# Two-layer tower: the 16-head attention's first batch prepared two steps sooner, its leading score fills placed between the last feed-forward products

## What was changed

T0 and T1 of the first batch of the 16-head attention (step 16, HEADS_FIRST) move behind the down products of step 13, and its q0, q1, k0, k1, v0, v1 each behind one up product of step 14. The second batch's (SECOND) T, q and k, and all 21 leading score fills, move into step 15: a fill behind each up product, a fill behind each of T0 to k1, and the rest behind each 12 down products. The layer norms of both batches come one step sooner each. The normed rows of both batches lie in oT and the first batch's transposed rows in the buffer of group 0, so group 0 is filled once v1 has been computed. The rows of ones for group 3 are still sent when step 15's last product is done. The loads of the next stage's weights during the attention come some quads later.

```diff
+SECOND = HEADS_FIRST + 1
+EARLY = ["q0", "q1", "k0", "k1", "v0", "v1"]
+SOON = ["T0", "T1", "q0", "q1", "k0", "k1"]
...
-QUAD_SPLITS = {1: 11, 3: 12, 5: 13, 7: 14}
+QUAD_SPLITS = {3: 11, 5: 12, 7: 13, 9: 14}
+CHUNK_AT = {2: 0, 3: 1, 4: 2, 6: 3}
...
+        def xT_at(u, kk, cols):
+
+            return [groups[0][:, y, kk, cols] for y in range(2)] if u == HEADS_FIRST else xT_of(u % 2, kk, cols)
+
+        def xn_at(u):
+
+            return xn_own if u in (HEADS_FIRST, SECOND) else xn[:, u % 2, :, :]
...
             sync.wait_ge(odd_cleared, 2)
-            for x in range(2):
-                ones_out(x)
+            ones_out(1)
             stack_out(HEADS_FIRST)
+            filled(sync, (HEADS_FIRST, "v1"))
+            ones_out(0)
             for t in range(2):
                 group_read(t)
             sync.wait_ge(hid_split, hidden_before(HEADS_FIRST))
             ones_out(2)
             group_read(2)
+            least_out(0)
+            stack_out(SECOND)
             filled(sync, (HEADS_FIRST - 1, "z1"))
             ones_out(3)
             group_read(3)
-            least_out(0)
-            stack_out(HEADS_FIRST + 1)
...
# TensorE
                 elif s == "heads":
-                    if not same_last(u):
-                        for i in range(LEAD):
-                            fill(None, i)
-                            if i in LEAD_AT:
-                                project(u + 1, (u + 1, LEAD_AT[i]))
-                            if i == LEAST_AT:
-                                heads_key((u, "m0"))
...
-                        if u == HEADS_FIRST - 1 and m in (5, 6):
-                            project(u + 1, (u + 1, f"T{m - 5}"))
-                    nxt = prep_keys(u + 1)
+                        if u == HEADS_FIRST - 2 and m < len(EARLY):
+                            project(HEADS_FIRST, (HEADS_FIRST, EARLY[m]))
+                        if u == HEADS_FIRST - 1:
+                            fill(None, m)
                     if u == HEADS_FIRST - 1:
-                        for key in nxt[2:6]:
-                            project(u + 1, key)
+                        for x, k in enumerate(SOON):
+                            project(SECOND, (SECOND, k))
+                            fill(None, KF + x)
+                        heads_key((HEADS_FIRST, "m0"))
...
-                        ins.then_inc(ring_full, 1)
...
+                                if m == KF - 1 and t == 1:
+                                    ins.then_inc(ring_full, 1)
+                                i = KF + len(SOON) + 4 * x + 2 * t + m // 4
+                                if u == HEADS_FIRST - 1 and m % 4 == 3 and i < LEAD:
+                                    fill(None, i)
+                        if u == HEADS_FIRST - 3 and x:
+                            project(HEADS_FIRST, (HEADS_FIRST, "T0"))
+                            project(HEADS_FIRST, (HEADS_FIRST, "T1"))
...
# VectorE
-                    if m in (4, 6) and u == 4 * B - 2:
-                        norm_part(u + 2, m // 2 - 2)
-                    if m in (6, 7) and u == HEADS_FIRST - 1:
-                        take(u + 1, (u + 1, f"T{m - 6}"))
+                    if m in (4, 6) and u == HEADS_FIRST - 3:
+                        norm_part(HEADS_FIRST, m // 2 - 2)
+                    if 1 <= m <= 4 and u == HEADS_FIRST - 2:
+                        take(HEADS_FIRST, (HEADS_FIRST, EARLY[m - 1]))
+                    if m == 6 and u == HEADS_FIRST - 2:
+                        norm_part(SECOND, 0)
+                    if u == HEADS_FIRST - 1:
+                        scores_least(m)
                 low(KF - 1)
                 if u == HEADS_FIRST - 1:
...
+                    for x, k in enumerate(SOON):
+                        take(SECOND, (SECOND, k))
+                        scores_least(KF + x)
+                    least_low((HEADS_FIRST, "m0"))
+                    done = KF + len(SOON)
+                    for x, upto in ((0, LEAD - 3), (1, LEAD)):
+                        for i in range(done, upto):
+                            scores_least(i)
+                        residual(u, "xn", [x])
+                        done = upto
                     return
...
+                early = {HEADS_FIRST - 3: (HEADS_FIRST, (2, 3), (4,), (5,)), HEADS_FIRST - 2: (SECOND, (1, 2, 3), (4,), (5,))}
+                ahead, before_it, between, after_it = early.get(u, (0, (), (), ()))
+                for n in before_it:
+                    norm_part(ahead, n)
                 residual(u, "xn", [0])
                 for key in prep_keys(u + 1)[:2]:
                     take(u + 1, key)
+                for n in between:
+                    norm_part(ahead, n)
                 residual(u, "xn", [1])
+                for n in after_it:
+                    norm_part(ahead, n)
+                if u == HEADS_FIRST - 3:
+                    take(HEADS_FIRST, (HEADS_FIRST, "T0"))
+                    take(HEADS_FIRST, (HEADS_FIRST, "T1"))
```

More of the change, by code:

```diff
@@ L65, in norm_order @@
         out[u], out[u + 1] = out[u + 1], out[u]
+    out[4 * B - 1], out[4 * B] = out[4 * B], out[4 * B - 1]
     return out
@@ L132 @@
 AHEAD_AT = {(2, 1): "T0", (2, 3): "T1", (2, 8): "q0", (2, 10): "q1", (3, 0): "k0", (3, 2): "k1"}
-LEAD_AT = {2: "T0", 3: "T1", 6: "q0", 8: "q1", 10: "k0", 12: "k1"}
-LEAST_AT = 13
+SECOND = HEADS_FIRST + 1
+EARLY = ["q0", "q1", "k0", "k1", "v0", "v1"]
+SOON = ["T0", "T1", "q0", "q1", "k0", "k1"]
 def quad_of(t):
@@ L195, in step_keys @@
         inside = [key for c in range(QUADS) for f in range(FILLS) for key in fill_keys(u, c, f)]
-        lead = [] if same_last(u) else [(u + 1, LEAD_AT[i]) for i in sorted(LEAD_AT)] + own("m0")
-        return lead + inside + ([] if same_next(u) else own("n3", "y0", "y1", "z0", "z1"))
+        return inside + ([] if same_next(u) else own("n3", "y0", "y1", "z0", "z1"))
+    if u == HEADS_FIRST - 3:
+        return own(*[f"up{m}" for m in range(KF)]) + own("z0") + nxt + own("z1") + [(HEADS_FIRST, "T0"), (HEADS_FIRST, "T1")]
+    if u == HEADS_FIRST - 2:
+        ups = [key for m in range(KF) for key in own(f"up{m}") + ([(HEADS_FIRST, EARLY[m])] if m < len(EARLY) else [])]
+        return ups + own("z0") + nxt + own("z1")
     if u == HEADS_FIRST - 1:
-        return own(*[f"up{m}" for m in range(6)]) + nxt[:1] + own("up6") + nxt[1:2] + own("up7") + nxt[2:6] + own("z0", "z1") + nxt[6:]
+        return own(*[f"up{m}" for m in range(KF)]) + [(SECOND, k) for k in SOON] + [(HEADS_FIRST, "m0")] + own("z0", "z1")
     if s == "mlp":
@@ L260, in xn_count @@
 def xn_count(u):
-    return NORM_ORDER.index(u) - 3 * B + 1
+    return B + 1 + sum(x >= 4 * B for x in NORM_ORDER[:NORM_ORDER.index(u)])
 Y_FIRST = 5
@@ L368, in tower_kernel @@
         relu = probT[:, 0, :, :]
+        xn_own = oT[:, :, :].rearrange("p k t -> p (k t)").rearrange("p (t d) -> p t d", t=TT)
         pos = spare[:, :, :, :].rearrange("p a k t -> p (a k t)")[:, 0:TT * D].rearrange("p (t d) -> p t d", t=TT)
@@ L594, in load_chunk @@
                 if c == LATE:
-                    sync.wait_ge(xn_dve, B + 2)
+                    sync.wait_ge(xn_dve, xn_count(SECOND + 1))
                 dst = raw_slot(c)
@@ L701, in _ @@
                     stack_out(u + 2)
-                if t in (0, 1, 2, 4):
-                    load_chunk(LATE + min(t, 3))
+                if t in CHUNK_AT:
+                    load_chunk(LATE + CHUNK_AT[t])
             for c in range(LATE + 4, len(CHUNKS)):
@@ L934, in project @@
                     for t in range(TT):
-                        ins = pe.transpose(bank[:, t * P:(t + 1) * P], xn[:, p, t, c * P:(c + 1) * P], ident[:, :])
+                        ins = pe.transpose(bank[:, t * P:(t + 1) * P], xn_at(u)[:, t, c * P:(c + 1) * P], ident[:, :])
                     ins.then_inc(ring_full, 1)
@@ L949, in project @@
                     c0 = "qk".index(k[0]) * D + int(k[1]) * P
-                    split_chain(bank[:, :], [(both(heads_w, kk, slice(c0, c0 + P)), xT_of(p, kk, slice(0, T)))
+                    split_chain(bank[:, :], [(both(heads_w, kk, slice(c0, c0 + P)), xT_at(u, kk, slice(0, T)))
                                              for kk in range(KD)]).then_inc(ring_full, 1)
@@ L964, in project @@
                         ins = split_chain(bank[:, t * D:(t + 1) * D],
-                                          [(xT_of(p, kk, slice(tt * P, (tt + 1) * P)), both(w, kk, slice(c0, c0 + D)))
+                                          [(xT_at(u, kk, slice(tt * P, (tt + 1) * P)), both(w, kk, slice(c0, c0 + D)))
                                            for kk in range(KD)])
@@ L1274, in _ @@
                                              m == 0 and y + z == 0, m == KF - 1 and y == 1)
-                        ins.then_inc(ring_full, 1)
[L1276 to L1279, removed]
+                                if m == KF - 1 and t == 1:
[6 more added lines that the diff above has]
+                            project(HEADS_FIRST, (HEADS_FIRST, "T1"))
```

(67 more changed lines are left out.)

## The program it belongs to

```python
# second layer's end, B = 4, T = 512, D = 256
m = jax.nn.relu(h @ wup[l] + bup[l]) @ wdown[l] + bdown[l]      # 256 -> 1024 -> 256
h = _layer_norm(h + m, gm[l], bm[l])
...
h = h + _L0_attn_ref(_layernorm(h, axis=-1), W_key, W_query, W_value, W_proj)
# _L0_attn_ref: 16 heads of 16
scores = jnp.einsum('bhqd,bhkd->bhqk', q, k) * hd ** (-0.5)
scores = jnp.where(causal, scores, -jnp.inf)
weight = jax.nn.softmax(scores, axis=-1)
out = jnp.einsum('bhqk,bhkd->bhqd', weight, v)
```

## Where the time went without the edit

| | us |
|---|---|
| median of 3 runs | 1251.55 (1250.25 to 1254.02) |
| profiled execution, its own time | 1256.93 |
| its span in the profile | 1255.1 |
| TensorE busy with matmuls | 1023.5 (82%) |
| VectorE busy | 729.5 (58%) |
| ScalarE busy | 425.9 (34%) |
| mean granted TensorE clock | 0.853 |

### Profiler output for the unedited kernel

The page is one execution under the profiler, slowest core; times in us unless marked ns, Lnnn a source line. Parts: engine busy times, 40 slices in busy tenths (PEclk is TensorE's granted clock), DMA queues, the critical chain, the costliest instruction groups (busy, mean ns, idle before and its releaser), DMA issues.

```text
span 1255.1 us, 16307 instructions
## 1 busy us (share of the span) xinstructions
PE 1023.5 (82%) x5748; PEld 801.6 (64%) x5748; DVE 729.5 (58%) x2003; ACT 425.9 (34%) x814; POOL 336.2 (27%) x253
## 2 busy tenths in 40 slices
PE   6788888786888886788888898999978675399992
PEld 5666777765677765444444345877766564399992
DVE  3555666544466756767766632677456555388660
ACT  1323222133321221545555452011233332266660
POOL 6001222125225200022221112000000025577984
PEclk8989888898898987677888675989998885699996
DMA  9250000001000004334142110000000031387754
GB/s 236 60 197 1 1 1 1 1 0 35 17 1 10 1 25 145 110 85 136 42 119 63 27 36 1 1 1 1 1 1 17 17 119 47 93 207 182 180 126 98
DMA packets 54585, 76.50 MB, mean 61 GB/s; under 512 B 8522, under 2 KB 34508, under 8 KB 54224
## 3 DMA queue, kind: packets, MB, share of 16 engines
q1 hardware_dynamic: 46320, 65.92, 16.9%
q0 software_dynamic: 8192, 9.65, 4.9%
HBM read 51.53 MB, written 27.74 MB: 63 GB/s over the span
## 4 chain that ended last, share of the span: by engine, by line
PE 43%; DVE 11%; POOL 5%; issue 5%; ACT 4%; DMA 3%; SPq 1%; POOLq 0%; DVEq 0%; ACTq 0%
PE ring L908 21%; PE s_bank L908 8%; PE pt_bank L908 7%; POOL summed L889 4%; PE o_bank L908 4%; DVE s_bank L1925 2%; DMA summed<-probT,target 1%; DVE hid_hl L1993 1%; DVE xT_hl L1799 1%; PE ring L935 1%; DVE stats L1718 1%; PE ring L1076 1%; DVE xn L1736 1%; POOL wide_hl L879 1%; DVE hid_hl L2002 1%
## 5 line engine op out<-in xcount | busy, mean ns | idle before, releaser
L908 PE MATMUL ring<-wide_hl,hid_hl 128*128 128x256 f32 x1344 | 185.9, 299 | 27.5 <-DVE hid_hl L1993 21.8
L908 PEld LDWEIGHTS ring<-wide_hl,hid_hl 128*128 128x128 f32 x1344 | 177.4, 205 | 34.9 <-DVE hid_hl L1993 25.4
L1925 DVE CUSTOM_DVE_ANT_0 s_bank<-s_bank,causal 128x512 f32<-128x512 f32 (+3 forms) x256 | 121.7, 510 | 82.6 <-PE s_bank L908 82.1
L908 PE MATMUL s_bank<-group 48*128 48x128 f32 (+7 forms) x384 | 105.2, 455 | 34.2 <-DVE least L1925 16.4
L822 POOL TENSOR_TENSOR xn<-xn,rows 128x1024 f32<-128x1024 f32 x12 | 45.9, 3828 | 291.7 <-DVE xn L1736 291.7
L846 POOL TENSOR_SCALAR_AFFINE_SELECT weights<-weights 128x512 f32<-128x512 f32 x64 | 40.0, 637 | 286.0 <-ACT weights L1490 286.0
L908 PEld LDWEIGHTS s_bank<-group 48*128 48x128 f32 (+1 forms) x384 | 55.9, 229 | 91.4 <-DVE least L1925 65.5
L908 PE MATMUL ring<-xT_hl,wide_hl 128*128 128x512 f32 x384 | 96.7, 412 | 3.6 <-DVE xT_hl L1799 3.2
L889 POOL DMA_INDIRECT summed<-probT,target x48 | 83.7, 1743 | 28.3 <-issue 13.0
L1419 ACT ACTIVATE xT_hl<-ring 128x512 fp32r<-128x512 f32 x64 | 36.9, 596 | 155.3 <-PE ring L935 155.0
L908 PEld LDWEIGHTS ring<-xT_hl,wide_hl 128*128 128x128 f32 x384 | 75.0, 198 | 22.1 <-DVE xT_hl L1799 3.7
(11 more groups left out here) (239 smaller groups left out, 1960.0 us busy)
## 6 DMA issues: line engine op xcount, KB each, us to landing
qk<-in_w_rows SPq DMA_DIRECT2D x32, 512.0 KB, 4.7
stacks<-stacked SPq DMA_DIRECT2D x32, 256.0 KB
group<-stacks SPq DMA_DIRECT2D x64, 128.0 KB, 2.9
slots_x<-kvm SPq DMA_DIRECT2D x20, 256.0 KB, 4.4
probT<-slots_x SPq DMA_DIRECT2D x16, 260.0 KB
group<-stacks SPq DMA_DIRECT2D x64, 64.0 KB, 2.9
fold_raw<-in_fold_w SPq DMA_DIRECT2D x2, 1024.0 KB, 7.2
vodd<-in_L_tok_wup SPq DMA_DIRECT2D x4, 512.0 KB, 7.5
```

The lines of the kernel that those rows point to most:

```text
L908: return pe.matmul(out, lhsT, rhs, start=start, stop=stop, **kw)
L1925: ins = dve.tensor_tensor_reduce(out=cells, in0=cells, in1=causal[:, T - w:T], scale=1.0, scalar=3.0e38, op0=ALU.add, op1=ALU.min, accum_o ...
```

## Forecast, written ahead of the run

The prediction took one chain, mainly TensorE waiting for VectorE, to set the end: -22.6 us removed, +20.8 us of new waits, -2 us regained, about -4 us. It forecast 1247.5 us, 1240 to 1257; faster 0.50, same 0.26, slower 0.24.

## Measured

The kernel now needs 1.2% more time.

The changed kernel is slower: 1268.25 us by its median (1263.87 to 1272.2, four runs) against 1252.78 us for the kernel before in the same comparison, a ratio of 1.012 with a 95% interval from 1.0087 to 1.0152. A second comparison, beside other kernels, gave 1.0116 (1.0069 to 1.0164). The profiled execution of the changed kernel was the quickest of its four (1263.87 us), and that of the kernel before was one of its slower ones (1256.93 us), so the two traces differ by 7 us where the medians differ by 15 us.

The account below looks back on a forecast made before the run.

Parts of the forecast that it names:

- the bank waits: Step 14: q1, k0, k1 and v0 each wait for a bank VectorE empties late, 2.70 us in the trace, some 10 us in four.
- the clock of that loop: Step 14's loop of up products and projections: the sum has no term for a falling clock, named only as the slower outcome.
- the end of step 13: After step 13's products: new transposes wait for residual additions and scaling, then the next step for their bank, 4.3 us.
- 22.6 us of waits and lower clock: Step 15 to the first weighed fill: TensorE's losses removable, 5.6 us up products, 7.7 idle, 2.8 q and k, 6.5 fills.
- 6.5 us of new waits: Step 15: second batch's q0 about 2.7 us, first down product 0.8 us, first weighed fill about 3 us.
- The 2 us to be regained behind the loop: Step 14: its slower loop lets VectorE keep up, regaining about 2 us.
- the way to the other side: New loop: gaps lower the clock, 48 up and 36 projection products cost about 8 us more, time 1256 us; slower 0.24.
- wait of 2.70 us: Trace row of the kernel before: a wait for a bank, used to price the four new waits of step 14.

## Afterwards

### Why the prediction was wrong: a loop priced at the full clock, and moved loads left out of the sum

The forecast was 1247.5 us (1240 to 1257), 4 us faster; the changed kernel took 1268.25 us against 1252.78 us. The main cause of the slower time is the loop of step 14 (the third batch's feed-forward), in which six of the up products are now followed by a projection of the attention: TensorE waits there for a PSUM bank that VectorE empties late, and its clock falls. With one move on VectorE (empty that bank before casting the next up product's result) step 14 fell from 54.6 to 41.2 us and the kernel from a ratio of 1.012 to 1.0027, which is 0.0093 x 1254 = 12 us (7 us between the medians taken side by side, 1266.04 and 1259.18 us). The second cause is that the next stage's weights are loaded and split later in the attention: put back as before, the ratio was 1.0065 instead of 1.012, 7 us. With both mended the kernel took 1250.76 us, ratio 0.9965 (0.9937 to 0.9992), slightly faster than before the change.

The prediction had the bank waits in its sum. Two of its steps failed: it left the clock of that loop up in the sum, where the fall measured 5.4 us (point 3), and it had no term for the moved loads, some 7 us (point 5). A third was mis-sized, the end of step 13, by 3 us (point 4).

1. **What the change takes away: right.** The prediction counted 22.6 us of waits and lower clock among step 15's up products, in front of the first group of queries and keys, and in the leading fills. Less the 10 us of products moved out, and with the 6.5 us of new waits that it put there, step 15 up to the first weighed fill should have gone from 73.6 to about 47.5 us. It took 49.3 us, at a clock of 0.97 instead of 0.81. The trace has the forecast waits: 1.80 us ahead of the second batch's q0 (2.7 forecast), 0.79 us ahead of the first down product (0.8) and 2.68 us ahead of the first weighed fill (3; the trace names no releaser for that one).

2. **The bank waits of step 14: seen, and nearly right in size.** Four waits of 2.5 us were forecast, 10 us. They were 2.50, 4.01, 2.50 and 2.50 us, 11.5 us; the second is longer because VectorE scaled a norm's rows (1.38 us) in front of the bank. The 2 us to be regained behind the loop were there too: TensorE's waits in step 14 outside the loop fell from 5.1 to 2.4 us, 2.7 us. What the sum did not ask is why the bank waits should be there at all: VectorE sat idle for 2.5 to 6.1 us ahead of the cast that came first in its list, and for the last 1.6 to 2.5 us of that the other bank stood full, its high part already taken by ScalarE.

```profile
419.49 1.67 PE L925 MATMUL ring<-group,proj_hl 128*128 128x512 f32 x6 [2.50 <-DVE stacked L1835]
420.99 1.56 PE L925 MATMUL ring<-xT_hl,wide_hl 128*128 128x512 f32 x6
426.56 2.93 PE L925 MATMUL ring<-group,proj_hl 128*128 128x512 f32 x6 [4.01 <-DVE stacked L1835]
429.28 2.52 PE L925 MATMUL ring<-xT_hl,wide_hl 128*128 128x512 f32 x6
434.30 2.54 PE L925 MATMUL ring<-group,proj_hl 128*128 128x512 f32 x6 [2.50 <-DVE stacked L1837]
436.64 2.27 PE L925 MATMUL ring<-xT_hl,wide_hl 128*128 128x512 f32 x6
441.41 2.78 PE L925 MATMUL ring<-values_hl,group 128*128 128x256 f32 x12 [2.50 <-DVE stacked L1837]
443.99 2.03 PE L925 MATMUL ring<-xT_hl,wide_hl 128*128 128x512 f32 x6
```

3. **The clock in that loop: left up in the sum, and it fell.** The sum priced the loop's products at the full clock and named the fall only as the way to the other side. In the rows above, groups of six products of 128x512 behind the 4 us wait took 2.93, 2.52, 2.54 and 2.27 us, where 1.67 and 1.56 us stand ahead of it, and from 426.56 to 445.86 us the granted clock is 0.70 on average, part of it at the lower level of 1.2 GHz. Six groups in a row cost 15.1 us instead of 9.7 us (their times with VectorE's move), 5.4 us more. The row from which the prediction took its wait of 2.70 us had shown this already, with 356 ns a product behind the wait instead of 237; its price for the fall, about 8 us, is 10 us by these two figures and 84 products. That waits and clock go together was tried: with 32 extra products in the waits, whose result nobody read, TensorE had more to do and the step was 4 us shorter, at 0.94 instead of 0.85. The Trainium skill says so in "TensorE: Matmul & The Clock Gate", Part 1 (The HAM clock gate): the clock has two levels, and activity releases the lower one; the run with the extra products agrees, 50.7 us against 54.6 us. Waits and clock together come to 11.5 - 3.4 (what VectorE's move left of the waits) + 5.4 = 13.5 us, the 54.61 - 41.15 us measured.

4. **The end of step 13: mis-sized by 3 us.** Forecast were 4.3 us of waits for the new transposes and for the bank behind them; the trace has 3.11 + 1.07 us. But step 13 grew by 8.8 us, and only 1.1 us of that are the transposes themselves. Most of the rest, 3.2 us, lies in front of its first down products, a place that the sum did not look at, where TensorE waited 0.91 + 1.01 + 1.80 + 4.08 us, 7.8 us, against 2.76 + 1.80 us before the change; all but the 0.91 us ended with VectorE. The norm's scaling, which the change put there, took 2.83 us while GpSimd split weights, and 1.38 us where it did not:

```profile
386.88 2.83 DVE L1756 TENSOR_SCALAR h<-h,mv,rstd 128x256 f32<-128x256 f32 x4
387.31 1.26 POOL L542 TENSOR_TENSOR proj_hl<-vodd,proj_hl 128x512 fp32r<-128x512 f32 x1
388.96 0.61 POOL L540 CAST values_hl<-vodd 128x512 fp32r<-128x512 f32 x1 [0.38 <-DMA vodd<-in_heads_v]
389.64 0.41 DVE L2023 CAST hid_hl<-probT 128x512 fp32r<-128x512 f32 x1
...
391.77 6.25 PE L925 MATMUL ring<-wide_hl,hid_hl 128*128 128x256 f32 x30 [4.08 <-DVE hid_hl L2014]
```

   The Trainium skill, "GPSIMD Engine Reference", section 1 (Specifications), says that GpSimd and VectorE share their SBUF interfaces, with contention for some of VectorE's instructions; the trace agrees, 2.83 us against 1.38 us, though no run took GpSimd's work away from there. Moving the last scaling of step 13 in front of the residual made the step 3 us shorter (38.8 us) and left step 14 at 53.4 us: this end of the step is a small part.

5. **The moved loads: left out.** The diff moves the loads and splits of the next stage's weights two quads later each (a quad is 12 fills of the attention), and the sum has no term for it. Putting them back was worth 0.0055 x 1254 = 7 us in the changed kernel and 0.0062 x 1254 = 8 us on top of VectorE's move; moved alone in the kernel before, they gave 1.0034 (1.0000 to 1.0068), 4 us. Three comparisons point the same way, in the second of them with intervals that are apart; the first two set ratios from different comparisons side by side. How the loads cost it is open: no trace shows it. The runs' mean granted clocks go with it: 0.851 with the loads later against 0.859 with them as before, where VectorE's move is in; 0.852 against 0.855 where it isn't; 0.850 against 0.852 in the kernel before.

6. **The sum by stage.** Against the forecast, step 13 was 3.1 us worse (41.65 against 38.5: 32.9 + 4.3 of waits + 1.3 of transposes), step 14 was 6.2 us worse (54.6 against 48.4: 31.7 + 10 of waits + 8.7 of products - 2), step 15 was 1.8 us worse. That turns -4 us into +7, which two traces of each kernel show (145.6 and 145.7 us from the start of step 13 to the first weighed fill, against 138.2 and 138.1 us). The other 7 to 8 us of the medians' difference are of the size that the loads' comparisons give. With both mended, the medians gain 0.0035 x 1254 = 4.4 us, as much as the trace of that kernel saves from the start of step 13 to the first weighed fill (133.7 us).

What stays open is where in the attention the loads cost their time, and whether the change lengthens the attention by itself. In eleven profiles of kernels with the same products in the attention its length lay between 255.9 and 265.8 us. It was 255.9 to 258.8 us in the four with the leading fills behind step 15, as before the change, and 258.9 to 265.8 us in the seven with them inside step 15, whether the loads stood early (263.6 and 263.8 us) or late. Against a loss of that size stand the medians of the kernel with both mended, which leave no room for it; its profiled execution was one of its slower ones (1255.92 us beside a median of 1250.76 us). And the length does not go with the kernel's median: the kernel before with the loads moved alone had 256.0 us in a quick execution, the changed one with them put back 263.8 us in its slowest. Whether the attention hangs on the moment at which it starts wasn't shown either: 2.8 us of extra products in step 13 of the kernel before moved its start by 0.7 us only, and the kernel took 1256.24 us beside 1254.41 us.

### What to carry to other kernels

Where products of two chains alternate in a ring of two PSUM banks, write down for each the order in which the emptying engine's list has them; a bank emptied one place too late cost a wait in each of four rounds here, and an idle VectorE in front of a full bank was the sign of it. Where the row that prices a wait shows slower products behind it, put both into the sum, not the second as a tail. And give every moved line of a diff a term, side moves of loads too: when an undo is cheap, time the parts apart, since one profile of a stage whose length varies by 10 us cannot show a part worth 7.

### What the runs showed of the hardware

The attention's products are the same in every kernel here, yet their clock is not, and its length follows. Two profiles by the same three quads (a quad is 12 fills; a stretch runs from one quad's turned leasts to the next quad's; columns as in the stretches above), first the kernel before, then the changed kernel with the last scaling of step 13 moved in front of the residual:

```profile
578.49:595.96 17.47, 15.15 (x104) 8.83 (x102) 12.45 (x42) 10.14 (x21) 2.10 (x4) 0.79 0.64 184
595.96:615.36 19.40, 16.73 (x95) 9.16 (x93) 13.20 (x51) 9.97 (x19) 6.22 (x7) 0.82 0.16 43
615.36:631.27 15.91, 14.62 (x96) 8.14 (x94) 11.14 (x39) 8.73 (x19) 2.10 (x5) 1.00 0.19 51
```

```profile
581.11:603.63 22.52, 18.24 (x103) 10.04 (x101) 12.44 (x42) 10.31 (x21) 2.50 (x4) 0.65 0.63 170
603.63:624.77 21.14, 19.42 (x95) 10.28 (x93) 13.24 (x51) 10.05 (x18) 5.85 (x6) 0.66 0.14 40
624.77:644.35 19.58, 18.79 (x95) 10.45 (x94) 11.17 (x39) 8.72 (x19) 2.09 (x4) 0.72 0.24 68
```

The same three quads took 52.8 us at clocks of 0.79 to 1.00 and 63.2 us at 0.65 to 0.72, with the same work on VectorE (36.8 and 36.9 us busy). So in a stage whose granted clock lies between the two levels the same products, with the loads and splits of weights at other places among them, differed by 10 us in three quads from one kernel's profile to another's, and by 2.7 us over the whole attention between two executions of the kernel before. A gain ahead of such a stage may not be seen in one run.
